# Four coupled edits in a four-layer attention and FFN kernel: probe schedule and fillers, keys and values moved one stage forward, weighted expert rows, stores inside the last stage

## What was changed

1. Layer 1 attention: the probes' lead grows by one at each of the first four steps, not at every fourth; 40 fillers, not 20, ahead of the probes; 6 fillers ahead of the first scores, and 2 after each probe of the first five steps.
2. The layer 2 projections of keys and values, the norm of the keys and the zero-padded value tiles move from layer 2 attention to the layer 1 FFN, beside its routing (22 + 14 fillers go); their weights are loaded during layer 1 attention. Layer 2 attention works in halves: the second half's queries are turned after two score units, and 6, 18 and 8 fillers are added.
3. Layer 3 FFN: each slot's row also carries its weight, ScalarE applies it as it copies the expert's result out of PSUM, and VectorE only adds. Four row buffers, not two; three PSUM banks for the shared branch's up and two for its down products, not four and four; expert results in banks of their own, so that the expert tiles start, and the shared pieces after them, without a wait for all of VectorE's work. Both results of two batches come in one transfer. X is stored in pairs of batches, each once it is final, in the stage itself.
4. Both mixture FFNs: fillers between the transposes (8), after them (5) and in the router's product (4).

```diff
-        return min(PROBE_STEPS, n + 1 + STEPS_H + 4 + min(n // 4, 4)) if n >= 0 else STEPS_H + 4
+        return min(PROBE_STEPS, n + 1 + STEPS_H + 4 + min(n, 4)) if n >= 0 else STEPS_H + 4
...
-            keep_busy(nc, T, 0, 20)
+            keep_busy(nc, T, 0, 40)
...
+            keep_busy(nc, T, 6, 6)
             for n in range(B * STEPS_B):
                 scores(n // STEPS_B, n % STEPS_B)
                 for m in range(probed(n - 1), probed(n)):
                     probes(m)
+                    if n <= 4:
+                        keep_busy(nc, T, 7, 2)
...
+            pe.wait_ge(T.l2_w_in, 48)
+            keys(0)
+            keys(1)
+            keys(2)
             turn_xn(nc, pe, T, xn_ready, xn_turned)
+            keys(3)
...
-            keep_busy(nc, T, 3, 22)
+            for p in range(4):
+                values(p)
             for b in range(B):
                 pe.wait_ge(t_ready, b + 1)
+                if b % 4 == 0:
+                    pe.wait_ge(v_ready, 4 * (b // 4 + 1))
...
+            turn_heads(KN, 0, 0, k_turned)
+            turn_heads(KN, 0, 1, k_turned)
+            keep_busy(nc, T, 7, 6)
...
+            turn_x(0)
+            queries(0)
+            turn_x(1)
+            queries(1)
+            pe.wait_ge(kT_ready, 2 * DC)
+            keep_busy(nc, T, 0, 18)
             pe.wait_ge(q_ready, 4)
             turn_heads(QN, 4, 0, q_turned)
-            values(2)
-            values(3)
-            pe.wait_ge(q_ready, 8)
-            turn_heads(QN, 4, 1, q_turned)
-            pe.wait_ge(v_ready, DC * B)
+            keep_busy(nc, T, 0, 8)
...
             for n in range(B * UNITS):
                 scores(n)
+                if n == 1:
+                    pe.wait_ge(q_ready, 8)
+                    turn_heads(QN, 4, 1, q_turned)
...
+                if shape.by_token:
+                    nc.scalar.activation(Y[t % n_y], PS[:, y_bank(t), 0:D], ACT.Copy, scale=LOADED[:, t % n_rows, D + 1:D + 2]).then_inc(y_ready, 1)
+                    return
...
             shared_pieces(0, before)
-            pe.wait_ge(x_done, 2 * before)
+            if not shape.by_token:
+                pe.wait_ge(x_done, 2 * before)
...
+            def routed_pair(g):
+                dve.wait_ge(gathered[g], 16)
+                pair = slice(2 * g, 2 * g + 2)
+                steps.mark(nc.vector.tensor_tensor(X[:, pair, :], X[:, pair, :], PAIRED[:, pair, 0, :], ALU.add))
+                steps.settle()
+                nc.vector.tensor_tensor(X[:, pair, :], X[:, pair, :], PAIRED[:, pair, 1, :], ALU.add).then_inc(final_ready, 1)
...
+            for g in range(B // 2):
+                sp.wait_ge(final_ready, g + 1)
+                sp.dma_start(T.out[2 * g:2 * g + 2].rearrange("b p d -> p b d"), X[:, 2 * g:2 * g + 2, :]).then_inc(T.out_stored, 16)
+            sp.wait_ge(T.out_stored, 16 * (B // 2))
```

More of the change, by code:

```diff
@@ L1115, in turn_xn @@
                 t.then_inc(xn_turned, 1)
+            if c == 0 and busy_bank is not None:
+                keep_busy(nc, T, busy_bank, 1)
 def copy_xnT(nc, act, T, xn_turned, xnT_ready, bank=0):
@@ L1122, in copy_xnT, with __init__, mean_squares, inverse_root @@
                              ACT.Copy).then_inc(xnT_ready, 1)
+L2_GROUPS = 4
+class L2Keys:
+    def __init__(self, T):
+        self.take = take = Arena(T)
+        self.KRAW = take(B * D).rearrange("p (b d) -> p b d", b=B)
+        self.KN = take(B * D).rearrange("p (b d) -> p b d", b=B)
+        self.SQ = take(2 * B * D).rearrange("p (k b d) -> p k b d", k=2, b=B)
+        self.MS = take(2 * B * L2_H).rearrange("p (k b h) -> p k b h", k=2, b=B)
+        self.RMS = take(2 * B * L2_H).rearrange("p (k b h) -> p k b h", k=2, b=B)
+        self.NEWTON = take(B * L2_H).rearrange("p (b h) -> p b h", b=B)
+    def mean_squares(self, nc, dve, side, h, squared, sums, ms_ready, sums_before):
+        for b in batches_of(h):
+            dve.wait_ge(squared, b + 1)
+            nc.vector.tensor_reduce(self.MS[:, side, b, :], self.SQ[:, side, b, :].rearrange("p (h d) -> p h d", h=L2_H),
+                                    AX.X, ALU.add).then_inc(sums, 1)
+        dve.wait_ge(sums, sums_before + 4 * h + 4)
+        some = slice(4 * h, 4 * h + 4)
+        nc.vector.tensor_scalar(self.MS[:, side, some], self.MS[:, side, some], 1.0 / L2_HD, RMS_EPS, ALU.mult, ALU.add).then_inc(ms_ready, 1)
+    def inverse_root(self, nc, act, side, h, n, ms_ready, log_ready, root_ready):
+        some = slice(4 * h, 4 * h + 4)
+        act.wait_ge(ms_ready, n + 1)
+        nc.scalar.activation(self.RMS[:, side, some], self.MS[:, side, some], ACT.Ln).then_inc(log_ready, 1)
+        act.wait_ge(log_ready, n + 1)
+        nc.scalar.activation(self.RMS[:, side, some], self.RMS[:, side, some], ACT.Exp, scale=-0.5).then_inc(root_ready, 1)
+    def newton(self, nc, dve, steps, side, h, n, root_ready):
+        some = slice(4 * h, 4 * h + 4)
+        dve.wait_ge(root_ready, n + 1)
+        rms, ms, fix = self.RMS[:, side, some], self.MS[:, side, some], self.NEWTON[:, some]
+        steps.mark(nc.vector.tensor_tensor(fix, rms, rms, ALU.mult))
+        steps.settle()
+        steps.mark(nc.vector.tensor_tensor(fix, fix, ms, ALU.mult))
+        steps.settle()
+        steps.mark(nc.vector.tensor_scalar(fix, fix, -0.5, 1.5, ALU.mult, ALU.add))
+        steps.settle()
+        return nc.vector.tensor_tensor(rms, rms, fix, ALU.mult)
 def l1_ffn(nc, T, sem):
@@ L1131, in l1_ffn @@
     LOW = ER + EXPERTS
-    take = Arena(T)
+    L2K = L2Keys(T)
+    VZ = T.padded_tiles[:2 * B]
+    take = L2K.take
     WT = take(DC * D).rearrange("p (c o) -> p c o", c=DC)
@@ L1158, in _, with keys, values @@
             rstd_in_halves(nc, pool, T, var_ready, rstd_ready)
+            for b in range(B):
+                if b % 4 == 0:
+                    pool.wait_ge(krms_ready, b // 4 + 1)
+                nc.gpsimd.tensor_tensor(L2K.KN[:, b, :].rearrange("p (h d) -> p h d", h=L2_H), L2K.KRAW[:, b, :].rearrange("p (h d) -> p h d", h=L2_H),
+                                        over_last(L2K.RMS[:, 0, b, :], L2_HD), ALU.mult).then_inc(k_ready, 1)
+            pool.wait_ge(k_ready, B)
         @block.tensor
         def _(pe):
-            keep_busy(nc, T, 7, 14)
+            def keys(p):
+                for b in (2 * p, 2 * p + 1):
+                    for c in range(DC):
+                        t = nc.tensor.matmul(PS[:, 4 + p, (b % 2) * D:(b % 2 + 1) * D], T.CTXT[:, c, b * S:(b + 1) * S], T.l2_wkv[:, c, 0:D],
+                                             start=(c == 0), stop=(c == DC - 1))
+                t.then_inc(k_mm, 1)
+            def values(p):
+                for b in (2 * p, 2 * p + 1):
+                    for c in range(DC):
+                        t = nc.tensor.matmul(PS[:, p, (b % 2) * D:(b % 2 + 1) * D], T.CTXT[:, c, b * S:(b + 1) * S], T.l2_wkv[:, c, D:2 * D],
+                                             start=(c == 0), stop=(c == DC - 1))
+                t.then_inc(v_mm, 1)
+            pe.wait_ge(T.l2_w_in, 48)
+            keys(0)
+            keys(1)
+            keys(2)
             turn_xn(nc, pe, T, xn_ready, xn_turned)
+            keys(3)
             pe.wait_ge(w_in, 48)
             pe.wait_ge(xnT_ready, 4)
+            pe.wait_ge(k_copied, 3)
             for b in range(B):
@@ L1187, in _, with copy_keys, value_tiles @@
         def _(act):
-            copy_xnT(nc, act, T, xn_turned, xnT_ready)
+            nc.scalar.preload_act_table_set("natural_log_exp_and_others")
+            def copy_keys(p):
+                act.wait_ge(k_mm, p + 1)
+                nc.scalar.activation(L2K.KRAW[:, 2 * p:2 * p + 2, :], PS[:, 4 + p, :].rearrange("p (b d) -> p b d", b=2), ACT.Copy).then_inc(k_copied, 1)
+            def value_tiles(p):
+                act.wait_ge(v_mm, p + 1)
+                for b in (2 * p, 2 * p + 1):
+                    for c in range(DC):
+                        nc.scalar.activation(value_blocks(VZ[2 * b + c], L2_HD),
+                                             PS[:, p, (b % 2) * D + c * P:(b % 2) * D + (c + 1) * P]
+                                             .rearrange("p (j g d) -> p g j d", j=4, g=L2_GROUPS), ACT.Copy).then_inc(v_ready, 1)
+            for p in range(3):
+                copy_keys(p)
+            copy_xnT(nc, act, T, xn_turned, xnT_ready)
+            copy_keys(3)
+            act.wait_ge(k_copied, 4)
+            for b in range(B):
+                nc.scalar.activation(L2K.SQ[:, 0, b, :], L2K.KRAW[:, b, :], ACT.Square).then_inc(k_squared, 1)
+            value_tiles(0)
             act.wait_ge(gap_ready, 1)
             nc.scalar.activation(R.gap, R.gap, ACT.Exp).then_inc(exp_ready, 1)
+            for p in range(1, 4):
+                value_tiles(p)
             for k in range(2):
@@ L1193, in _ @@
                 nc.scalar.activation(TWT[:, k * HALF:(k + 1) * HALF], PS[:, k, :], ACT.Copy).then_inc(tT_ready, 1)
+            for h in range(2):
```

(100 more changed lines are left out.)

140 lines of the change are left out of this document (64 added, 76 removed).

## What the kernel has to compute

```python
# layer 1 attention: 16 heads of width 8 over 256 positions, softmax with a row maximum, masks
# layer 1 FFN: x @ W.T plus a top-2 mixture of 8 experts of rank 16, weights = softmax of two logits
...
# layer 2 attention: 32 heads of width 8; q comes from x, k and v come from ctx alone
k = kv[..., 0].transpose(0, 2, 1, 3)
v = kv[..., 1].transpose(0, 2, 1, 3)
q = _rmsnorm(q)
k = _rmsnorm(k)
...
# layer 3 FFN: top-2 of 8 experts (256 -> 176 -> 256) plus a shared branch of width 352
out = jnp.einsum('teh,ehd,te->td', h, w_down, combine)
sgate = jax.nn.sigmoid(xf @ shgate_w)[:, None]
sh = jax.nn.silu(xf @ shw_gate) * (xf @ shw_up) @ shw_down
out = out + (sgate * sh).astype(jnp.float32)
```

## Baseline

| what | value |
|---|---|
| median of 3 runs | 937.58 us (932.97 to 950.75) |
| the profiled execution's own time | 939.82 us |
| its span | 938.0 us |
| TensorE (PE) busy | 830.1 us, 88% |
| VectorE (DVE) busy | 499.0 us, 53% |
| ScalarE (ACT) busy | 299.8 us, 32% |
| GpSimd (POOL) busy | 215.5 us, 23% |
| granted TensorE clock, mean | 0.953 |

### Its profile

One profiled execution on the slowest core, in us unless ns is written; L12 is line 12 of the kernel. 1 busy time (PEld: TensorE's weight loads), 2 busy tenths in 40 slices (PEclk: granted clock), 3 DMA queues, 4 the chain that ended last, 5 costly groups with the idle time before them and its releaser, 6 DMA issues. The chain is left out here.

```text
span 938.0 us, 16909 instructions
## 1 busy us (share of the span) xinstructions
PE 830.1 (88%) x6685; PEld 639.8 (68%) x6685; DVE 499.0 (53%) x1059; ACT 299.8 (32%) x479; POOL 215.5 (23%) x232
## 2 busy tenths in 40 slices
PE   4886767999999789898999999999998887898995
PEld 3673365444444677566888999999986566786764
DVE  4896886558783459245413332333126599543324
ACT  3245712335556125652111121222113332112330
POOL 1000000348879202000140000000061100253550
PEclk9998898679999999998999999999999999799998
DMA  7803317224300100003991011110032000732324
GB/s 232 253 10 102 94 30 188 68 53 127 76 3 2 57 1 1 2 3 122 389 402 51 29 35 46 35 45 29 23 91 69 0 3 1 212 102 79 105 89 140
DMA packets 63984, 79.71 MB, mean 85 GB/s; under 512 B 8787, under 2 KB 57155, under 8 KB 62627
## 3 DMA queue, kind: packets, MB, share of 16 engines
q1 hardware_dynamic: 58995, 68.08, 23.3%
q0 software_dynamic: 3408, 9.32, 2.9%
q10 hardware_dynamic: 1504, 1.25, 0.4%
HBM read 54.61 MB, written 23.61 MB: 83 GB/s over the span
## 5 line engine op out<-in xcount | busy, mean ns | idle before, releaser
L1811 PE MATMUL PS<-XN,arena 128*128 128x128 f32 x920 | 106.5, 275 | 0.0
L1811 PEld LDWEIGHTS PS<-XN,arena 128*128 128x128 f32 x920 | 104.6, 192 | 0.1
L1750 PE MATMUL PS<-XNT,arena 128*128 128x256 f32 x448 | 104.1, 390 | 0.5 <-ACT arena L1943 0.5
L981 DVE TENSOR_REDUCE arena<-PS 128x2 f32<-128x512 f32 x128 | 82.0, 685 | 29.6 <-PE PS L839 29.0
L1750 PEld LDWEIGHTS PS<-XNT,arena 128*128 128x128 f32 x448 | 87.3, 196 | 13.2 <-ACT arena L1943 0.9
L948 ACT ACTIVATE arena<-PS 128x1024 f32<-128x1024 f32 x64 | 65.2, 1024 | 65.6 <-PE PS L861 60.8
L1102 PE MATMUL PS<-ident 128*128 128x128 f32 x546 | 72.0, 290 | 11.6 <-PEq L2578 10.9
L795 POOL TENSOR_TENSOR arena<-arena 128x1024 f32<-128x1024 f32 x32 | 75.1, 2354 | 29.8 <-PE PS L886 27.5
L1102 PEld LDWEIGHTS PS<-ident 128*128 128x128 f32 x546 | 69.3, 206 | 14.7 <-issue 13.0
L2059 DVE TENSOR_TENSOR arena<-CTX,PS 128x256 f32<-128x256 f32 x56 | 23.4, 421 | 96.8 <-ACT CTX L1931 96.7
L2124 DVE TENSOR_TENSOR XN<-CTX,PS 128x640 f32<-128x640 f32 x23 | 18.9, 822 | 102.2 <-ACT CTX L1956 102.2
(11 more groups left out here) (312 smaller groups left out, 1380.4 us busy)
## 6 DMA issues: line engine op xcount, KB each, us to landing
arena<-in_l2f_gate_up SPq DMA_DIRECT2D x10, 1280.0 KB
arena<-in_l2f_down SPq DMA_DIRECT2D x10, 640.0 KB
scr_k<-arena SPq DMA_DIRECT2D x24, 192.0 KB, 2.5
arena<-scr_k SPq DMA_DIRECT2D x8, 576.0 KB
arena<-scr_q SPq DMA_DIRECT2D x24, 192.0 KB
arena<-in_l3f_gate_up SPq DMA_DIRECT2D x10, 352.0 KB
named_rows<-arena SPq DMA_DIRECT2D x1, 2955.5 KB, 27.5
arena<-named_rows SPq DMA_DIRECT2D x23, 128.5 KB, 2.1
```

Of the source, the lines that this page charges most:

```text
L981: nc.vector.tensor_reduce(MX[:, b, PC * k:PC * k + PC], PS[:, (RING * (2 * b + k // HH) + k % HH) % 2, :].rearrange("p (c s) -> p c s", c=PC),
L1750: t = nc.tensor.matmul(PS[:, up_bank(n), half * QUARTER:(half + 1) * QUARTER], WSGU[p // 4][:, c, half * cols + starts[k]:half * cols + st ...
L1811: i = nc.tensor.matmul(HELD_GU[t % 2][:, j * P:(j + 1) * P], HELD[t % 2][j // chunks][:, c, j % chunks * P:(j % chunks + 1) * P], ROWST[:, ...
```

## Forecast, written ahead of the run

TensorE was taken to set the pace nearly everywhere that the change acts. The terms, -8 - 5 + 2 - 1 - 4 - 1 = -17 us, were rounded to 922 us for seams, with a range of 910 to 934 us.

## Timing with the edit

The edit saved 1.4% of the run time.

The changed kernel took 926.5 us (median of 4 runs, 925.0 to 934.2) against 939.9 us (4 runs, 933.0 to 950.8): ratio 0.986, interval 0.982 to 0.990. Run again on the chip of a later comparison it gave 0.987 (0.980 to 0.994). The span of the profiled execution went from 938.0 to 925.4 us and the mean granted clock from 0.953 to 0.977. Several kernels here had a single slow execution at a lower granted clock (the changed kernel one of 956.4 us at 0.939), which are left out of all times and ratios, and as the profiles of the kernels with the lead alone and with the fillers alone put back fell into such executions, no stage times are read from those two.

The account below looks back on a forecast made before the run.

Parts of the forecast that it names:

- The rounding of the forecast up to 922 us: Whole kernel: the sum of -17 us was rounded to 922 us for seams that take some back.
- Layer 1 attention, forecast -8 us: Layer 1 attention, 170 to 200 us: fillers and front-loaded probes lift the clock for most of it, less their cost; -8 us.
- The ceiling of 13 us: Layer 1 attention, 170 to 200 us: the 169 matmuls would take 16.8 us at the full-clock pace; at most 13 us saved.
- The fillers as the cause: Layer 1 attention: fillers, with the front-loaded probes, should lift the clock from 0.50, but cost matmuls themselves; within the -8 us.
- Values in the layer 1 FFN, forecast +2 us: Layer 1 FFN: the values' 7.1 us of matmuls replace 5.1 us of fillers; +2 us.
- Keys and values out of layer 2 attention, forecast -5 us: Start of layer 2 attention: keys and values leave, but norms, queries and turning stay in a row, fillers are added; -5 us.
- -1 in the tiles: Last FFN, 838 to 913 us: TensorE is busy 71.0 of 75 us at full clock; freed waits give perhaps 1 us.
- -4 at the end: End of the last FFN: unweighted adds of whole pairs and stores that start earlier should save 4 us.
- -1 at the router: Router stretch, 809 to 819 us, at clock 0.66: fillers may save 1 us after their own cost.
- Seams: Unplaced losses between parts of the kernel, expected to take some gain back; covered only by rounding to 922 us.
- The feared other side: Layer 1 attention's clock stays 0.50, fillers cost twice as much, values stall the routing's transposes, eating the end's gain: 941 us.

## Review

### Why the prediction was right

The time came out at 926.5 us, against a forecast of 922 us with a range of 910 to 934 us. The main cause is that three separate stretches became shorter. In the pair of profiles, 12.6 us apart, layer 1 attention gave 5.1 us, the layer 2 keys and values 3.9 us (5.7 us in layer 2 attention less 1.8 us in the layer 1 FFN) and the last FFN 5.2 us, and the layer 2 FFN took 1.6 us back. About two thirds, 8 us of some 12 to 13, come without layer 1 attention: with both of its edits taken out again, the kernel still took 0.991 (0.988 to 0.995) of the time before, 932.9 us. The rest is layer 1 attention. The terms added up to -17 us, 4 us more than these profiles show. Layer 1 attention gave 2.9 us less than its term, the tiles of the last FFN missed theirs in this execution, and the layer 2 FFN had none. The rounding of the forecast up to 922 us took in part of that, without saying where it would arise.

1. *Layer 1 attention, forecast -8 us.* Right in kind, too large. In the pair of profiles the stage went from 175.5 to 170.4 us, in a second profile of the changed kernel to 173.1 us, and the whole times give 4 to 5 us for both of its edits. The ceiling of 13 us took the whole stretch from 170 to 200 us at the full pace. In fact the clock still fell to 0.52 and 0.79 in the first ten microseconds, 36 of the 242 matmuls in this stretch are fillers that take 6.8 us themselves, and the first exponential came 1.5 us later behind the norm, held by a transfer while the clock was full. The steps themselves saved 6.6 us (132.8 to 126.2 us from the first exponential to the last).
2. *The fillers as the cause.* Shown, with a smaller size. With them alone taken out of the changed kernel it took 933.9 to 937.5 us, at the old clock of 0.954 to 0.960, where three kernels of the same comparison that kept them took 922.9 to 932.7 us. Put alone into the kernel before, they gave a ratio of 0.997 (0.994 to 1.000). The faster lead of the probes shows no gain in whole times: with it alone put back the kernel took 925.9 to 930.8 us. Whether it helps inside the stage is open: the fillers without it left the stage at 174.1 us in one profile, and fillers and lead together gave 168.0 to 173.1 us in five.
3. *Values in the layer 1 FFN, forecast +2 us.* 1.8 us (32.8 to 34.6 us), in every execution. 7.1 us of projection stand where 5.1 us of fillers stood. Before, the transposes behind them waited 1.1 us for the routing's result; now that result is there first, and they wait for the projection.
4. *Keys and values out of layer 2 attention, forecast -5 us.* 5.7 us in the pair of profiles (88.7 to 83.0 us); other executions of the changed stage took 81.5 to 86.0 us. With both stages as before in the otherwise changed kernel they took 32.8 and 88.7 us again, 3.9 us more together. 14 us of projection left, but the way to the first scores shortened by only 6.2 us (29.0 to 22.8), because the queries' norm on VectorE and ScalarE stands there in a row and TensorE fills 6.1 us of it.
5. *Last FFN, forecast -1 in the tiles, -4 at the end, -1 at the router.* The end gave 4.7 us (15.1 to 10.4 us behind the start of the last down product): 1.9 us by the lighter adds, and of the other 2.8 us 2.6 by the stores, as with these back in a block of their own the tail was 13.0 us. The stretch from the norm to the first tile gave 1.6 us, and 0.6 to 1.0 us in other executions; without its fillers it took 50.3 us in place of 47.2 to 48.1. The tiles took 1.1 us more in the profiled execution (60.9 to 62.0 us), as rows came late three times in the loop, by 0.17 to 0.52 us. But in the changed kernel's second profile and in four other kernels with the same tiles they took 60.1 to 60.4 us, so the forecast gain is there, some 0.7 us.
6. *Seams.* The layer 2 FFN took 1.6 us more (283.5 to 285.1 us), a cost that the forecast had only as a rounding. Its new fillers put off the first matmuls of the shared branch from 10.2 to 11.8 us behind the norm. Leaving the fillers out does not give this back, as these matmuls then take 11.3 us in place of 10.6 us at a lower clock, and the stage 285.2 us. Where TensorE happened to have its full clock there, the same matmuls took 8.9 us and the stage 283.4 us.

The feared other side, a clock that stays low and fillers that then cost double, did not come: of the eight runs of the changed kernel behind these figures none was above 934.9 us. What the clock does around the fillers agrees in kind with the Trainium skill, "TensorE: Matmul & The Clock Gate", the part on the HAM clock gate: "the default state is throttled, and activity releases the throttle." The stretch from 150 to 170 us, where TensorE waited 5.1 us for one transfer before, went from a granted 0.83 to 1.00 with the fillers in it. Elsewhere in the kernel before the trace does not agree, and the measurement decides: from 170 to 200 us TensorE counts as busy for 29.2 of 30 us, and the granted clock was 0.50.

### What to carry to other kernels

Before fillers are added for the clock, split the slow stretch into what TensorE computes and what it waits for: only the first part pays, and the mean granted clock counts both. The fillers' own time goes off the gain. Independent work is best moved to where TensorE multiplies fillers under another engine's chain; what it leaves behind shortens only to the next chain. At the end of a kernel, let each finished part be stored at once, in the stage that makes it final: that is a gain the trace shows exactly even where whole times are too noisy. Before a late row or a longer stage in one profile is explained, look for it in a second execution.

### What was not expected

- The kernel before ran from 933.8 to 947.4 us within one comparison, with mean granted clocks of 0.946 to 0.962; the changed kernel took 924.6 us at 0.974 and 934.9 us at 0.963, about 1 us for each 0.001.
- The same clock does not mean the same time in two kernels: with layer 1 attention put back, a run at 0.956 took 932.6 us, while the kernel before needed 941.1 us at 0.956 in the same comparison.
- The unchanged front, up to layer 1 attention's norm, took 139.2 to 143.7 us from one profile to the next.
